# Attention scores and probabilities in TensorE tiles of 64 columns, masking of probabilities on GpSimd

### What does this kernel compute?

```python
x = L0_attn_x                       # 1 x 2048 x 128
h = layernorm(x)
q, k, v = h @ Wq.T, *split(h @ Wkv.T, 2)        # 16 heads of 8
sim = where(causal_mask, -max, (q * 8**-0.5) @ k.T)
e = exp(sim - max(sim, -1))
x = x + ((e @ v) / (sum(e) + 1e-8)) @ Wo.T
h = layernorm(x)
gate, y = fp4_linear(h, w_gate), fp4_linear(h, w_up)
x = x + fp4_linear(silu(gate) * y, w_down)
```

### Which lines change?

Queries lie in `QP` as [pair, block of 16, head of the pair, 16] instead of [pair, head, 256]. One product then holds 64 columns, a pair of heads by 32 queries, and a score or probability tile takes two products side by side in place of four. The strip mask is one product for each half of the rows, its weights `mask_rows`. The mask product for probabilities is gone: after ScalarE's exponential, GpSimd writes zeros where a key lies behind a query (step `zero`, 64 of them), and `pv` waits for that. `pv` reads its moving operand in blocks of 16 columns. An idle step is one product of 384 columns instead of three of 128. The scheduler is told that TensorE's instructions come in pages of 256, not faster than one per 3.8 us, and has new durations and ranks, so the order on the engines differs. Cut to its core:

```diff
-WARM_UP = 40
-WARM_STEP = 3
+WARM_UP = 13
+WARM_COLS = 3
+PAGE = 256
+PAGE_US = 3.8
@@ stages
+    if kind == "zero":
+        return ("pool", 0.24),
         if kind == "pv":
-            return ("pe", 0.01 + n * 0.00167),
-        return ("pe", 0.01 + 4 * n / 2400 + 0.04 * on_diagonal(UNITS[u][0], kt)), ("act", 0.08 + 4 * n / 1200)
+            return ("pe", 0.2 + n * 0.00084),
+        return ("pe", 0.01 + 4 * n / 2400), ("act", 0.08 + 4 * n / 1200)
@@ make_orders
-        ends[task] = clock[eng] = start + time_of[task]
+        end = start + time_of[task]
+        if eng == "pe":
+            read += pe_instructions(step)
+            if read >= PAGE:
+                read, page_at = read - PAGE, max(start, page_at + PAGE_US)
+                end = max(end, page_at + 0.1)
+        ends[task] = clock[eng] = end
@@ operands
-        QP = sb("QP", [P, PAIRS, 2, OWN], BF16)
+        QP = sb("QP", [P, PAIRS, SUBS, 2, SUB], BF16)
+        mask_rows = sb("mask_rows", [P, HALF_ROWS], BF16)
@@ gpsimd
+                elif kind == "zero":
+                    u, kt = a
+                    slot = prob_no["prob", u, kt] % P_RING
+                    n = prob_width(UNITS[u][0], kt)
+                    block = probs[:, slot, 0:QUAD * n].rearrange("p (k i) -> p k i", k=2)[:, :, 0:2 * SUB].rearrange(
+                        "p k (h i) -> p k h i", h=2)
+                    pool.wait_ge(prob_done, prob_no["prob", u, kt] + 1)
+                    nc.gpsimd.affine_select(out=block, in_=block, compare_op=ALU.is_ge, fill=0.0, base=CORES - 1,
+                                            pattern=[[0, 2], [0, 2], [CORES, SUB]], channel_multiplier=-1).then_inc(prob_zeroed, 1)
@@ tensor: idle
-                    pe.matmul(ps[:, ACC_BANK, P:2 * P], ident_b[:], ident_b[:], start=True, stop=True, skip_group_check=True)
+                    pe.matmul(ps[:, ACC_BANK, P:(1 + WARM_COLS) * P], ident_b[:],
+                              ident_b[:].unsqueeze(1).broadcast_to([P, WARM_COLS, P]), start=True, stop=True, skip_group_check=True)
@@ tensor: score
-                        for h in range(QUAD):
-                            k, head = divmod(h, 2)
-                            mm = pe.matmul(ps[GROUP * h:GROUP * (h + 1), slot, col:col + w], QP[:, 2 * g + k, head, sub * SUB:(sub + 2) * SUB],
+                        for k in range(2):
+                            mm = pe.matmul(ps[HALF_ROWS * k:HALF_ROWS * (k + 1), slot, col:col + w],
+                                           QP[:, 2 * g + k, sub:sub + 2].rearrange("p s h i -> p (s h i)"),
                                            KP[:, 2 * g + k, k0:k0 + w], start=(col == 0), stop=True, skip_group_check=True)
                         col += w
-                        if diagonal:
-                            for h in range(QUAD):
-                                mm = pe.matmul(ps[GROUP * h:GROUP * (h + 1), slot, col - STRIP:col], ident_b[:, 0:GROUP],
-                                               strip_mask[:], start=False, stop=True, skip_group_check=True)
+                    strips = sum(diagonal for *_, diagonal, _ in banks)
+                    if strips:
+                        for k in range(2):
+                            mm = pe.matmul(ps[HALF_ROWS * k:HALF_ROWS * (k + 1), slot, CHUNK - strips * STRIP:CHUNK],
+                                           mask_rows[:],
+                                           strip_mask[:].unsqueeze(1).broadcast_to([P, strips, STRIP]),
+                                           start=False, stop=True, skip_group_check=True)
@@ tensor: prob
-                        for c in range(0, P, GROUP):
-                            mm = pe.matmul(tile[c:c + GROUP, k * w:(k + 1) * w], KP[:, 2 * g + k, kt * P + c:kt * P + c + GROUP],
-                                           QP[:, 2 * g + k, :, subs.start * SUB:subs.stop * SUB],
+                        for c in range(0, P, HALF_ROWS):
+                            mm = pe.matmul(tile[c:c + HALF_ROWS, k * w:(k + 1) * w], KP[:, 2 * g + k, kt * P + c:kt * P + c + HALF_ROWS],
+                                           QP[:, 2 * g + k, subs.start:subs.stop].rearrange("p s h i -> p (s h i)"),
                                            start=(k == 0), stop=True, skip_group_check=True)
-                    if on_diagonal(s, kt):
-                        for c in range(0, P, GROUP):
-                            mm = pe.matmul(tile[c:c + GROUP].rearrange("p (h i) -> p h i", h=QUAD)[:, :, 0:SUB],
-                                           ident_b[:, c:c + GROUP], prob_mask[:].rearrange("p (h i) -> p h i", h=QUAD),
-                                           start=False, stop=True, skip_group_check=True)
@@ tensor: pv
-                    pe.wait_ge(prob_done, i + 1)
+                    if on_diagonal(s, kt):
+                        pe.wait_ge(prob_zeroed, zero_no["zero", u, kt] + 1)
+                    else:
+                        pe.wait_ge(prob_done, i + 1)
...
-                                       probs[:, i % P_RING, h * n:(h + 1) * n], start=(kt == 0),
+                                       probs[:, i % P_RING, 2 * k * n:2 * (k + 1) * n].rearrange(
+                                           "p (s h i) -> p s h i", h=2, i=SUB)[:, :, head], start=(kt == 0),
```

More of the change, by code:

```diff
@@ L48 @@
 QUAD = 4
+HALF_ROWS = P // 2
 QUADS = HEADS // QUAD
@@ L222, in stages, with pe_instructions @@
     return STAGES[kind]
+def pe_instructions(step):
+    kind, *a = step
+    if kind == "score":
+        return 4 * len(score_banks(UNITS[a[0]][0])[a[1]]) + 4 * any(d for *_, d, _ in score_banks(UNITS[a[0]][0])[a[1]])
+    if kind in ("x_T", "proj_v", "max_T"):
+        return {"x_T": 4 * block_tiles(a[0]), "proj_v": 16, "max_T": 8}[kind]
+    return {"prob": 8, "pv": 16, "warm": 2, "gate_up": 8, "h_T": 8, "down_0": 8, "down": 8, "w_T": 16, "wd_T": 16}.get(kind, 4)
 def drained_by(step):
@@ L277, in needs @@
         c = kt // TILES
-        return (after("prob", u, kt) + after("proj_v", c) + after("counts", c) +
+        return (after("zero" if on_diagonal(UNITS[u][0], kt) else "prob", u, kt) + after("proj_v", c) + after("counts", c) +
                 (after("acc", u - 1) if kt == 0 and u > 0 else []))
+    if kind == "zero":
+        return after("prob", *a)
     if kind == "acc":
@@ L315 @@
 PROBS = [(u, kt) for u, (s, _) in enumerate(UNITS) for kt in range(key_tiles(s))]
+ZEROS = [(u, kt) for u, kt in PROBS if on_diagonal(UNITS[u][0], kt)]
 def all_steps():
@@ L326, in all_steps @@
     steps += [(kind, *p) for kind in ("prob", "pv") for p in PROBS]
+    steps += [("zero", *p) for p in ZEROS]
     steps += [(kind, u) for kind in ("max", "max_T", "acc", "out_T") for u in range(len(UNITS))]
@@ L336 @@
 URGENT_PATIENCE = 0.6
-PATIENCE = {"pe": 0.13, "act": 0.58, "vec": 0.03, "pool": 0.19, "sp": 0.07, "dma": 0.0}
-RANK = {"score": -5.81, "max": -20.66, "ffn": 6.82, "weights": 41.99, "setup": (-15.0, -14.0, -13.0, -12.0, -11.0), "proj_v": 5.9,
-        "pv_lag": -0.43}
+PATIENCE = {"pe": 0.07, "act": 0.97, "vec": 0.02, "pool": 0.19, "sp": 0.32, "dma": 0.0}
+RANK = {"score": -5.78, "max": -6.73, "ffn": 7.31, "weights": 82.39, "setup": (-14.90, -16.56, -13.70, -10.67, -4.99),
+        "proj_v": 2.02, "pv_lag": -0.38}
 def rank(step):
@@ L350, in rank @@
         return a[0] + RANK["max"]
-    if kind in ("prob", "pv"):
+    if kind in ("prob", "zero", "pv"):
         return a[0] + a[1] / key_tiles(UNITS[a[0]][0]) - (RANK["pv_lag"] if kind == "pv" else 0)
@@ L387, in make_orders @@
             before[step, eng] = need
-    fixed = [[("prob", *p) for p in PROBS], [("pv", *p) for p in PROBS]]
+    fixed = [[("prob", *p) for p in PROBS], [("pv", *p) for p in PROBS], [("zero", *p) for p in ZEROS]]
     for kind in IN_ORDER:
@@ L406, in make_orders @@
     to_reduce = []
+    read, page_at = 2 * WARM_UP, START["pe"]
     def release(task):
@@ L474, in bass_preln_attention_fp4_ffn @@
     score_no, prob_no = numbers("pe", "score"), numbers("pe", "prob")
+    zero_no = numbers("pool", "zero")
     pv_no, shared_no = numbers("pe", "pv"), numbers("pe", *SHARED_USERS)
@@ L511, in bass_preln_attention_fp4_ffn @@
         strip_mask = sb("strip_mask", [P, STRIP], BF16)
-        prob_mask = sb("prob_mask", [P, QUAD * SUB], BF16)
         head_scale = sb("head_scale", [P, 2], F32)
+        mask_rows = sb("mask_rows", [P, HALF_ROWS], BF16)
         minus_half = sb("minus_half", [P, TILES], F32)
@@ L576, in bass_preln_attention_fp4_ffn @@
         neg_max_done, neg_parts_done = sem("neg_max_done"), sem("neg_parts_done")
-        prob_filled, prob_done = sem("prob_filled"), sem("prob_done")
+        prob_filled, prob_done, prob_zeroed = sem("prob_filled"), sem("prob_done"), sem("prob_zeroed")
         pv_done, acc_drained = sem("pv_done"), sem("acc_drained")
@@ L679, in spread_to @@
             if b == "q":
-                return QP[:].rearrange("p a h i -> p a (h i)"), Q_PARTS
+                return QP[:].rearrange("p a s h i -> p a (s h i)"), Q_PARTS
```

(43 more changed lines are left out.)

### What did one profiled run look like?

How to read it: one execution, slowest core, us unless ns; L and a number is a source line. 1 busy time by engine, 2 the same in 40 slices (tenths; PEclk the granted TensorE clock), 3 DMA queues, 4 the chain that set the end, 5 groups by cost and what they waited for, 6 DMA issues and landing times.

```text
span 123.7 us, 6332 instructions; the slowest of 8 cores (119.0 to 123.7 us)
## 1 busy us (share of the span) xinstructions
PE 107.8 (87%) x2770; PEld 89.0 (72%) x2770; DVE 91.4 (74%) x287; ACT 68.8 (56%) x151; POOL 42.7 (35%) x104
## 2 busy tenths in 40 slices
PE   3999999799999849778998899889897589999952
PEld 3999698455798637753887778568687479999841
DVE  4789999599898948679899798779586036949600
ACT  4953684552487664547796787579779232120220
POOL 7559192675675100010020020002494905000450
PEclk9999999999999999999999999999999955899995
DMA  3992869767100000000000000000000000000000
GB/s 109 205 275 57 220 175 263 200 174 208 49 5 5 5 3 5 5 5 0 5 5 5 0 5 5 8 5 3 5 5 5 5 0 0 5 0 0 5 21 21
DMA packets 5166, 6.45 MB, mean 52 GB/s; under 512 B 635, under 2 KB 4219, under 8 KB 5139
## 3 DMA queue, kind: packets, MB, share of 16 engines
q1 hardware_dynamic: 4563, 4.74, 14.3%
q0 software_dynamic: 288, 0.79, 2.4%
q10 hardware_dynamic: 288, 0.52, 1.6%
HBM read 1.98 MB, written 0.13 MB: 17 GB/s over the span
## 4 chain that ended last, share of the span: by engine, by line
PE 73%; issue 9%; DVE 5%; DMA 3%; POOL 3%; ACT 2%; SPq 2%; POOLq 0%; ACTq 0%
PE ps L1121 14%; PE ps L1048 14%; PE ps L1079 13%; PE ps L1098 13%; DMA KP<-parts 3%; PE ps L1174 3%; PE ps L1141 3%; PE ps L1084 3%; SPq L742 2%; PE ps L1103 2%; PE ps L1154 2%; PE ps L1189 1%; PE ps L1150 1%; ACT probs L854 1%; PE ps L1135 1%
## 5 line engine op out<-in xcount | busy, mean ns | idle before, releaser
L854 ACT ACTIVATE probs<-ps 128x512 f32<-128x512 f32 (+3 forms) x96 | 40.6, 484 | 14.2 <-PE ps L1103 9.5
L944 DVE TENSOR_REDUCE part_max<-ps 128x1 f32<-128x512 f32 x64 | 40.8, 685 | 8.9 <-PE ps L1084 5.2
L1098 PE MATMUL ps<-QP,KP 128*32 128x256 bf16 (+7 forms) x768 | 33.4, 242 | 1.3 <-ACT probs L854 0.6
L1079 PE MATMUL ps<-KP,QP 128*32 128x512 bf16 (+1 forms) x320 | 31.8, 360 | 2.9 <-issue 2.1
L1121 PE MATMUL ps<-probs,V 128*9 128x128 f32 (+7 forms) x768 | 32.1, 242 | 2.2 <-issue 1.1
L1048 PE MATMUL ps<-ident_b 128*128 128x128 bf16 x370 | 27.4, 238 | 2.1 <-POOL ident_b L767 2.1
L1048 PEld LDWEIGHTS ps<-ident_b 128*128 128x128 bf16 x370 | 25.5, 109 | 3.9 <-POOL ident_b L767 2.1
L1098 PEld LDWEIGHTS ps<-QP,KP 128*32 128x32 bf16 x768 | 21.4, 96 | 4.7 <-ACT probs L854 2.0
L1121 PEld LDWEIGHTS ps<-probs,V 128*9 128x9 f32 x768 | 19.1, 90 | 5.7 <-issue 1.6
L1103 PE MATMUL ps<-prob_mask,ident_b 128*32 128x64 bf16 x256 | 16.2, 192 | 1.3 <-issue 1.3
L817 POOL CAST neg_parts<-neg_max 128x4 bf16<-128x4 f32 x8 | 1.5, 188 | 43.6 <-DVE neg_max L952 43.6
(11 more groups left out here) (109 smaller groups left out, 147.8 us busy)
## 6 DMA issues: line engine op xcount, KB each, us to landing
KP<-parts SPq DMA_DIRECT2D x19, 128.0 KB, 2.7
x_sb<-x_keys SPq DMA_DIRECT2D x3, 256.0 KB, 6.5
QP<-parts SPq DMA_DIRECT2D x5, 128.0 KB, 2.9
KP<-parts POOLq DMA_DIRECT2D x5, 128.0 KB, 2.8
wgu_in<-w_gate_up SPq DMA_DIRECT2D x1, 352.0 KB
wa<-w_attn ACTq DMA_DIRECT2D x1, 256.5 KB, 3.1
x_sb<-x_keys ACTq DMA_DIRECT2D x1, 256.0 KB, 6.3
wd_in<-w_down SPq DMA_DIRECT2D x1, 176.0 KB
```

What stands on the lines that cost most here:

```text
L854: nc.scalar.activation(probs[:, i % P_RING, 0:n], ps[:, bank_of[step], 0:n], ACT.Exp).then_inc(prob_done, 1)
L944: ins = nc.vector.tensor_reduce(part_max[:, u, r, slot:slot + 1], filled_bank, AX_X, ALU.max)
L1079: mm = pe.matmul(ps[GROUP * h:GROUP * (h + 1), slot, col:col + w], QP[:, 2 * g + k, head, sub * SUB:(sub + 2) * SUB], KP[:, 2 * g + k, k0: ...
L1098: mm = pe.matmul(tile[c:c + GROUP, k * w:(k + 1) * w], KP[:, 2 * g + k, kt * P + c:kt * P + c + GROUP], QP[:, 2 * g + k, :, subs.start * S ...
```

### How fast was the old version?

| | before |
|---|---|
| median of 2 runs | 124.67 us (123.72 to 125.62) |
| the profiled execution: its own time, its span | 125.55 us, 123.7 us |
| cores, span | 119.0 to 123.7 us |
| busy: PE, DVE, ACT, POOL | 107.8, 91.4, 68.8, 42.7 us |
| TensorE products (and as many weight loads) | 2,770 |
| the chain that ended last | PE 73%, issue 9%, DVE 5%, DMA 3%, POOL 3%, ACT 2% |
| mean granted clock of TensorE, core 0 | 0.958 |

### Faster or slower?

The edit cost 1.7% of the run time.

| | before | after |
|---|---|---|
| median | 125.15 us (123.72 to 126.76, 10 runs) | 127.48 us (125.85 to 130.16, 11 runs) |
| ratio | 1 | 1.0174, 95% interval 1.0111 to 1.0238 |
| the profiled execution, its span | 125.55 us, 123.7 us | 129.08 us, 127.1 us |
| TensorE products | 2,770 | 1,641 |

The change made the kernel slower by 1.7%. The forecast was 118.2 us, 5.2% less than the 124.7 us before.

The account below looks back on a forecast made before the run. TensorE's instruction supply was taken to bound 40 to 95 us. Gains of 5.5 us there and 1 us in 20 to 40 us gave 124.7 - 6.5 = 118.2 us, range 113.5 to 122.8.

Parts of the forecast that it names:

- the columns that they stream: Scores and probabilities, 40 to 95 us: columns streamed hardly change, since two tiles of 64 side by side replace four of 32.
- way to the other side: Products of probabilities, reading 16-column blocks: 0.1 us more per group, 96 groups, 9.6 us, end about 128 us; slower by over 2%: 0.06.
- the fetch of instructions: TensorE, 40 to 95 us: 14 packets in 55 us, one per 3.9 us, was taken to limit the stretch.
- TensorE's issue gaps: Chain of waits: 9% of the span (11 us) where TensorE waited for no data, put down to instruction fetch.
- the nine packets forecast: TensorE, 40 to 95 us: about 1,190 products remain, nine packets, 35 us at the same pace, so fetch stops limiting.
- VectorE is the next limit: VectorE, 40 to 95 us: its 44.6 us stay untouched; with waits the stretch takes 49 to 50 us, 5.5 us gained.
- GpSimd's zeroing off the path: GpSimd, 40 to 95 us: 64 zeroings between exponential and product, hidden by twelve buffers except at a unit's end.
- the gain before and after attention: Outside attention: 1 us gained in 20 to 40 us, where setup fills VectorE; nothing before and after.

### Why was the prediction wrong?

The main cause of the measured outcome is that TensorE pays about 0.12 us each time the column width of its tiles changes. The change put scores and probabilities into tiles of 64 columns and left the products with V at 32, and the order lets them take turns: 148 changes between the two kinds. A group of four products with V of 128 queries rose from 218 to 336 ns. With the tiles put back to 32 columns and everything else of the change kept, the kernel took 116.82 us, against 127.48 us for the change and 126.22 us for the kernel before on that chip; from the first score to the last product with V it took 67.5 us, against 79.6 and 72.2 us (medians over the cores). In the kernel before, 64-column probability tiles alone made it 134.76 us where it took 123.93.

Point by point:

- The forecast priced the new tiles by the columns that they stream, which "hardly change", and put the turns between tiles of two widths at nothing. This was the step that failed. 74 round trips at 0.238 us are 17.6 us of TensorE's time that the sum did not have; putting all tiles back to 32 columns gave 12.1 us of it back in that stretch, until VectorE was nearly full. Scores and probabilities were looked at alone, and nothing was asked about what runs between them.
- The forecast's way to the other side was that each group of products with V would take 0.1 us longer and the kernel end at about 128 us. Group and end came out so (0.12 us, 127.48 us), but the reason given, reading in blocks of 16 columns with gaps, was wrong: with a contiguous operand the group still took 0.34 us. That the end agrees is luck: the loss was 10.7 us and not 9.6, the rest of the change won 9.4 us and not 6.5, and not every group was longer, but each turn.
- The forecast took the fetch of instructions for the bound of the stretch, and said that fewer instructions would take TensorE's issue gaps away. The gaps went: their share in the chain fell from 9% to 1%. That the fetch made them is not shown, and two runs point two ways. Between 40 and 95 us on core 1, the changed kernel with all tiles at 32 columns took 14 packets of instructions for 1,836 products, and the kernel before 14 for 1,816. At the same pace TensorE waited on "issue" for 0.3 us (0.3 to 1.0 by core) where before it was 4.2 (3.1 to 5.7), so that this pace is no bound by itself. The kernel before with 64-column probability tiles, which keeps the old order and runs fewer products in this time (1,240), had no such wait. Whether the gaps come from the fetch in the old order or from something else stays open. The sum also counted 1,849 products in the stretch before, where the groups of the trace add up to 1,789; the nine packets forecast come out either way, and nine were measured.
- That VectorE is the next limit, and GpSimd's zeroing off the path, was right, but hidden. VectorE was busy 39.2 of 40 us with all tiles at 32 columns, and 38.6 with the products with V in fours; leaving the zeroing out gave 127.54 us. The rest of the change, without the 64-column tiles, was worth 9.4 us where 6.5 was forecast. In the stretch of attention it was less than forecast (67.5 for 72.2 us, 4.7 us), and 3.7 us lie behind it (20.9 for 24.6 us). How much of it is order, idle products or fewer masks was not separated.
- The forecast put the gain before and after attention at nothing, which was off as well: behind the last product with V the changed kernel took 20.0 us where the one before took 23.0 to 25.9 us by core. Part of it goes with the clock: the 25.9 us are of core 0, whose clock in 95 to 105 us was 0.73 of full speed before and 1.00 after, and the 23.0 us are of core 1, at 1.00 there in both. How much is idle products, and how much order, was not separated.

The price could have been read before. In the chain of the kernel before (core 0), a score bank of four 512-column products takes 0.33 us beside idle products on the whole array (line 1048), and 0.21 to 0.22 us among other 32-column tiles:

```profile
28.02 0.27 PE ps L1048 x3
28.29 0.33 PE ps L1079 x4
28.62 0.61 PE ps L1048 x9
29.23 0.33 PE ps L1079 x4
29.55 0.61 PE ps L1048 x9
...
60.74 0.21 PE ps L1079 x4
```

Nine idle products take 0.61 us there and three take 0.27. Six more add 0.34 us, 0.057 us each, so that three alone would be 0.17: here too every change of width adds 0.10 to 0.12 us.

### What carries over to other kernels?

Before changing the tile size of one kind of product, count how often it takes turns on TensorE with products of another size, and price each change at 0.12 us; the chain of waits shows it as the same step lasting longer beside one neighbour than beside another. Give all kinds that alternate one size even where that doubles the instructions, or issue the odd kind in groups: in fours, the stretch of attention went from 79.6 to 69.8 us and the changed kernel from 127.5 to 117.4 us.
A saving in instructions is worth at most the gaps that it takes away, here 9% of the chain, and gaps can go without it: at the same pace of products the changed kernel with all tiles at 32 columns kept 0.3 us of 4.2.

### What did the runs show of the hardware?

- The cost of a change lies on both sides: at full clock a step of 64 columns is 96 ns longer ahead of a 32-column one and 24 ns longer behind it, and a step of 32 columns is 104 to 118 ns longer ahead of a 64-column one.
- Between steps of one size there is none: two 64-column products of 512 columns take 216 ns, as four 32-column ones do.
- A moving operand in blocks of 16 columns with gaps streams as fast as a contiguous one (0.34 us in both, 0.22 us with all tiles at 32 columns).
- TensorE's busy time rose with fewer products (107.8 us for 2,770 before, 118.0 us for 1,641 after): the time of a change counts as busy on the page of the profile. The weight loads' "issue" rows point at it, and the start-to-start times of steps show it.
